# Layer 0, first mixing: unsplit rows times the unsplit mixing matrix, one accumulator bank

**Trace summary.** One profiled execution on the slowest core, in us unless ns is written; L12 is line 12 of the kernel. 1 busy time (PEld: TensorE's weight loads), 2 busy tenths in 40 slices (PEclk: granted clock), 3 DMA queues, 4 the chain that ended last, 5 costly groups with the idle time before them and its releaser, 6 DMA issues.

```text
span 2578.1 us, 47425 instructions
## 1 busy us (share of the span) xinstructions
PE 2540.5 (99%) x13346; PEld 2157.3 (84%) x13346; DVE 1806.5 (70%) x4206; ACT 1505.0 (58%) x2842; POOL 1632.1 (63%) x2535
## 2 busy tenths in 40 slices
PE   7999999999999999999999999999999999999999
PEld 6878888888888888888888888888888887888887
DVE  7777777777777676666666667767676677677776
ACT  5555555555555654545454546666666666676665
POOL 7577666667667653333334335776777778877777
PEclk9999999999999999999999999999999999999999
DMA  4111111111111321111111112222213223434443
GB/s 135 56 56 46 39 47 39 43 45 43 39 43 49 97 80 58 47 57 43 61 43 59 45 51 93 78 86 94 100 61 102 92 85 109 150 128 146 151 142 122
DMA packets 146773, 196.92 MB, mean 76 GB/s; under 512 B 55571, under 2 KB 56595, under 8 KB 146710
## 3 DMA queue, kind: packets, MB, share of 16 engines
q1 hardware_dynamic: 138560, 183.55, 21.7%
q10 hardware_dynamic: 8150, 12.61, 1.5%
HBM read 129.00 MB, written 67.11 MB: 76 GB/s over the span
## 4 chain that ended last, share of the span: by engine, by line
PE 70%; POOL 10%; issue 10%; DVE 6%; ACT 2%; DMA 1%; POOLq 0%; ACTq 0%; DVEq 0%
PE ps L729 20%; PE ps L731 19%; PE ps L730 19%; PE ps L746 6%; PE ps L782 3%; POOL w_lo L1849 3%; PE ps L749 2%; POOL x_res L1992 2%; POOL normed L1978 1%; POOL rstd L1882 1%; DVE stats L1533 1%; POOL row_lo L1849 1%; ACT wide L1060 1%; ACT w_hi L1063 1%; DVE wide L1619 0%
## 5 line engine op out<-in xcount | busy, mean ns | idle before, releaser
L729 PE MATMUL ps<-w_hi,col_hi 128*128 128x512 f32 (+1 forms) x2024 | 798.7, 395 | 3.9 <-DVE w_lo L1407 1.5
L731 PE MATMUL ps<-w_hi,col_lo 128*128 128x512 f32 (+1 forms) x2024 | 778.8, 385 | 0.0
L730 PE MATMUL ps<-w_lo,col_hi 128*128 128x512 f32 (+1 forms) x2024 | 777.1, 384 | 0.0
L731 PEld LDWEIGHTS ps<-w_hi,col_lo 128*128 128x128 f32 x2024 | 381.1, 188 | 77.9
L729 PEld LDWEIGHTS ps<-w_hi,col_hi 128*128 128x128 f32 x2024 | 381.5, 189 | 72.9 <-issue 3.1
L730 PEld LDWEIGHTS ps<-w_lo,col_hi 128*128 128x128 f32 x2024 | 382.3, 189 | 67.8
L729 PE MATMUL ps<-w_hi 128*128 128x512 f32 (+1 forms) x992 | 374.0, 377 | 11.2 <-DVE wide L1428 5.2
L1063 ACT ACTIVATE col_hi<-ps 128x512 fp32r<-128x512 f32 x456 | 262.8, 578 | 186.8 <-PE ps L749 124.1
L731 PE MATMUL ps<-w_hi,w_lo 128*128 128x512 f32 (+1 forms) x992 | 360.9, 364 | 0.0
L730 PE MATMUL ps<-w_lo,w_hi 128*128 128x512 f32 (+1 forms) x992 | 360.1, 363 | 0.0
L1849 POOL TENSOR_TENSOR row_lo<-normed,row_hi 128x512 fp32r<-128x512 f32 x160 | 207.5, 1297 | 181.7 <-ACT row_hi L1063 181.3
(11 more groups left out here) (204 smaller groups left out, 5268.8 us busy)
## 6 DMA issues: line engine op xcount, KB each, us to landing
out<-x_res SPq DMA_DIRECT2D x256, 256.0 KB, 2.0
x_in<-out SPq DMA_DIRECT2D x192, 256.0 KB, 2.8
x_res<-out SPq DMA_DIRECT2D x128, 256.0 KB, 4.4
x_in<-x SPq DMA_DIRECT2D x64, 256.0 KB, 2.6
adj_in<-adj_t SPq DMA_DIRECT2D x96, 64.0 KB, 2.3
raw<-wk ACTq DMA_DIRECT2D x14, 256.0 KB, 4.2
raw<-w ACTq DMA_DIRECT2D x12, 256.0 KB, 2.7
raw<-w0a ACTq DMA_DIRECT2D x8, 256.0 KB, 4.5
```

Source lines behind the costliest of these rows:

```text
L729: nc.tensor.matmul(out_ap, lhs_hi, rhs_hi, start=start, stop=False, **checks)
L730: nc.tensor.matmul(out_ap, lhs_hi, rhs_lo, start=False, stop=False, **checks)
L731: return nc.tensor.matmul(out_ap, lhs_lo, rhs_hi, start=False, stop=stop, **checks)
```

**Timings so far.**

- time, median of 3 runs: 2580.8 us (2578.23 to 2582.59)
- span of the profiled execution: 2578.1 us
- TensorE busy: 2540.5 us, 99% of the span
- VectorE / ScalarE / GpSimd busy: 1806.5 / 1505.0 / 1632.1 us
- TensorE busy in the first 40 us: 27.23 us
- TensorE busy in 320:360, 360:400, 400:440 us: 40.00, 39.64, 39.63 us
- granted TensorE clock in those stretches: 1.00

**Task.**

```python
h = jnp.maximum(_layernorm(x, axis=-1), 0.0)           # x: [128, 64, 512], adj: [128, 64, 64]
x = x + _L0_gnn_ref(h, adj, W1, b1, gamma, beta, W2, b2)

def hypergraph_conv(x, adj, W, b):
    H = (adj != 0)                                     # incidence
    w = adj.reshape(N, -1)[:, :C]                      # first row: hyperedge weights
    xw = x @ W.T
    Dn = 1 / (H @ w);  Be = 1 / H.sum(axis=1)
    m = Be[:, :, None] * (H^T @ xw)
    return Dn[:, :, None] * (H @ m) + b
def _L0_gnn_ref(x, adj, W1, b1, gamma, beta, W2, b2):  # 512 -> 1024 -> 512
    h = layer_norm(relu(hypergraph_conv(x, adj, W1, b1)), gamma, beta)
    return hypergraph_conv(h, adj, W2, b2) + x
```

**Patch.** For layer 0 the ReLU of the layer norm is no longer split into `row_hi` and `row_lo` for the first mixing. ScalarE copies M whole from the accumulator into `adj_in[:, t]` (over the adjacency, once `w_sum` has been made from it) before it makes `adj_hi`. Step `adj0` on TensorE is four fp32 matmuls, 128 columns each, into one bank. ScalarE copies the result in one piece; VectorE's addition goes in groups 2 to 15, and in groups 0 and 1 one subtraction stands for two operations. SyncE's load of the next `adj_in` waits for the last `adj0` matmul of the group rather than for `w_sum`. The lists of steps are the same.

```diff
@@ load_adj (SyncE)
                     if before == 0:
-                        sp.wait_ge(s0["w_sum"], groups_before)
+                        sp.wait_ge(s0["adj0"], groups_before * SLOTS)
@@ TensorE
+            def mix_whole(t, rows, across):
+                for k in range(KB):
+                    last = nc.tensor.matmul(ps[:, t, 0, k * P:(k + 1) * P], rows[:, k * P:(k + 1) * P], across,
+                                            start=k == 0, stop=True, skip_group_check=True)
+                return last
...
                 if name == "adj0":
-                    pe.wait_ge(s0["d_sum"], i)
+                    pe.wait_ge(s0["m_full"], i)
                     if not first(g):
                         pe.wait_ge(s["final"], i - SLOTS)
-                    pe.wait_ge(s["split_lo"], nl(0, g, t))
-                    mix_transposed(t).then_inc(s0["adj0"], 1)
+                    pe.wait_ge(s["norm"], nl(0, g, t))
+                    mix_whole(t, normed[:, t, :], adj_in[:, t, :]).then_inc(s0["adj0"], 1)
@@ ScalarE
                 if layer == 0 and not first(g):
                     act.wait_ge(s["resid"], i - SLOTS)
+                    act.wait_ge(s0["adj0"], i - SLOTS)
...
-                if name == "split":
-                    split(0, g, t)
                 if name == "hyp":
                     act.wait_ge(s0["hyp"], i)
+                    act.wait_ge(s0["w_sum"], g + 1)
+                    copy(adj_in[:, t, :], ps[:, t, 1, 0:P]).then_inc(s0["m_full"], 1)
...
-                        copy(blocks(wide[:, t, 0:F]), halves(t)[0]).then_inc(s0["adj0_half"], 1)
+                        copy(wide[:, t, 0:F], ps[:, t, 0, :]).then_inc(s0["adj0_full"], 1)
@@ VectorE
-                if name == "adj0hi":
-                    if seven(g):
-                        dve.wait_ge(s0["adj0_half"], i)
-                        V.tensor_tensor(blocks(wide[:, t, 0:F]), halves(t)[1], blocks(wide[:, t, 0:F]), ALU.add
-                                        ).then_inc(s0["adj0_full"], 1)
-                    else:
-                        dve.wait_ge(s0["adj0_hi"], i)
...
-                        low_part(t, wide[:, t, 0:F], s0["adj0_half"], i).then_inc(s0["adj0_lo"], 1)
+                if name == "adj0hi" and not seven(g):
+                    dve.wait_ge(s0["adj0_hi"], i)
+                    lo_of(col_lo[:, t, :], ps[:, t, 0, :], col_hi[:, t, :]).then_inc(s0["adj0_lo"], 1)
```

More of the change, by code:

```diff
@@ L415, in graph_stack @@
         s0 = sems("l0_", "inc w_sum w_hi w_lo size binc hyp m_hi d_sum d_pos degree "
-                         "adj0 adj0_half adj0_full adj0_hi adj0_lo corners relu2 stats2 moments2 deviation2 "
+                         "m_full adj0 adj0_full adj0_hi adj0_lo corners relu2 stats2 moments2 deviation2 "
                          "norm2 tra tra_hi tra_lo lina trb trb_hi trb_lo linb rowb_hi rowb_lo adjb "
@@ L790, in sevenths @@
                 if name == "p1":
+                    pe.wait_ge(s0["d_sum"], n(g, a))
                     pe.wait_ge(s0["adj0_lo"], n(g, a))
@@ L793, in sevenths @@
                 if name == "p2":
+                    pe.wait_ge(s0["d_sum"], n(g, b))
                     pe.wait_ge(s0["adj0_full"], nf(g, b))
@@ L823, in hyper @@
                 if name == "adj0":
-                    pe.wait_ge(s0["d_sum"], i)
+                    pe.wait_ge(s0["m_full"], i)
                     if not first(g):
                         pe.wait_ge(s["final"], i - SLOTS)
-                    pe.wait_ge(s["split_lo"], nl(0, g, t))
-                    mix_transposed(t).then_inc(s0["adj0"], 1)
+                    pe.wait_ge(s["norm"], nl(0, g, t))
+                    mix_whole(t, normed[:, t, :], adj_in[:, t, :]).then_inc(s0["adj0"], 1)
                 if name == "lin1":
+                    pe.wait_ge(s0["d_sum"], i)
                     pe.wait_ge(s0["adj0_lo"], i)
@@ L862, in gcn @@
                 if name == "adj0":
-                    pe.wait_ge(s["split_lo"], nl(1, g, t))
+                    pe.wait_ge(s["split_lo"], i)
                     pe.wait_ge(s1["asplit_lo"], i)
@@ L1114, in normalise @@
                     act.wait_ge(s["resid"], i - SLOTS)
+                    act.wait_ge(s0["adj0"], i - SLOTS)
                 if layer == 1 and first(g):
                     act.wait_ge(s["resid"], n(FULL, t))
+                    act.wait_ge(s0["adj0"], n(FULL, t))
                 if layer == 1 and not first(g):
-                    act.wait_ge(s["split_lo"], nl(layer, g, t) - SLOTS)
+                    act.wait_ge(s["split_lo"], i - SLOTS)
                 nc.scalar.activation((x_in if layer >= 2 else normed)[:, t, :], x_in[:, t, :], ACT.Relu, bias=shift[:, t:t + 1],
@@ L1124, in split @@
                 act.wait_ge(s["norm"], nl(layer, g, t))
-                if layer == 0 and not first(g):
-                    act.wait_ge(s0["adjb"], n(g, t) - SLOTS)
-                elif layer == 1 and first(g):
+                if first(g):
                     act.wait_ge(s0["adjb"], n(FULL, t))
-                elif layer == 1:
+                else:
                     act.wait_ge(s1["adj2"], n(g, t) - SLOTS)
@@ L1147, in hyper @@
                         act.wait_ge(s0["tra"], i - SLOTS)
-                        copy(blocks(wide[:, t, 0:F]), halves(t)[0]).then_inc(s0["adj0_half"], 1)
+                        copy(wide[:, t, 0:F], ps[:, t, 0, :]).then_inc(s0["adj0_full"], 1)
                     else:
-                        copy(blocks(col_hi[:, t, :]), halves(t)[0]).then_inc(s0["adj0_hi"], 1)
+                        copy(col_hi[:, t, :], ps[:, t, 0, :]).then_inc(s0["adj0_hi"], 1)
                 if name == "adj0c":
@@ L1373, in _ @@
                 hyper(0, "norm", t, n(0, t))
-                hyper(0, "split", t, n(0, t))
             for t in range(SLOTS):
@@ L1382, in _ @@
             hyper(0, "norm", 2, n(0, 2))
-            hyper(0, "split", 2, n(0, 2))
             hyper(0, "adj0", 1, n(0, 1))
@@ L1389, in _ @@
             hyper(0, "norm", 3, n(0, 3))
-            hyper(0, "split", 3, n(0, 3))
             split_weights(6)
@@ L1468, in hyper @@
                     V.reduce_sum(deg[:, D_SUM, t:t + 1], ps[:, t, 1, P:P + 2], AX_X).then_inc(s0["d_sum"], 1)
-                if name == "adj0hi":
-                    if seven(g):
-                        dve.wait_ge(s0["adj0_half"], i)
-                        V.tensor_tensor(blocks(wide[:, t, 0:F]), halves(t)[1], blocks(wide[:, t, 0:F]), ALU.add
-                                        ).then_inc(s0["adj0_full"], 1)
-                    else:
-                        dve.wait_ge(s0["adj0_hi"], i)
-                        if not first(g):
-                            dve.wait_ge(s0["tra"], i - SLOTS)
-                        low_part(t, wide[:, t, 0:F], s0["adj0_half"], i).then_inc(s0["adj0_lo"], 1)
+                if name == "adj0hi" and not seven(g):
+                    dve.wait_ge(s0["adj0_hi"], i)
+                    lo_of(col_lo[:, t, :], ps[:, t, 0, :], col_hi[:, t, :]).then_inc(s0["adj0_lo"], 1)
                 if name == "sums0":
@@ L1887, in split @@
             def split(layer, g, t):
-                pool.wait_ge(s["split_hi"], nl(layer, g, t))
+                pool.wait_ge(s["split_hi"], n(g, t))
                 lo_of(row_lo[:, t, :], normed[:, t, :], row_hi[:, t, :]).then_inc(s["split_lo"], 1)
@@ L2065, in _ @@
             hyper(0, "stats", 1, n(0, 1))
-            hyper(0, "split", 0, n(0, 0))
-            hyper(0, "split", 1, n(0, 1))
             hyper(0, "stats", 2, n(0, 2))
```

**Effect.** Slower: a run takes 0.65% more time than it did.

The kernel after the change takes 2596.29 us (median of 4 runs, 2594.93 to 2596.92), the kernel before 2579.91 us (median of 4, 2578.23 to 2582.59). The ratio is 1.0065, 95% interval 1.0052 to 1.0078: 16.4 us slower. The forecast was 2592 us, between 2578 and 2603.

A forecast was written before the change was run, and what follows sets the result against it. The prediction took TensorE to bound layer 0, with hardly a gap between starts. It summed 2580.8 + 15.6 (late adjacency load) - 3 (start) - 1 (mixing) to about 2592 us, range 2578 to 2603.

The forecast's parts named there:

- The mechanism: Layer 0, groups 2 to 14: adjacency load issued only after the last mixing, hprep ahead of s5, p3 late; 15.6 us lost.
- The term for one stall: TensorE ahead of p3, groups 2 to 14: stall of 1.3 us, 1.2 counted, 13 x 1.2 = 15.6 us.
- the later wait of 0.35 us on VectorE: Later in each group: a wait of 0.4 us that may shrink, hence 1.2 of 1.3 us counted per stall.
- The term for the mixing: Layer 0 mixing: a tile goes from 0.87 to some 0.85 us, saving about 1 us over 64 tiles.
- The term for the start: First 40 us, TensorE busy 27: removed splits and additions shorten only the start, an estimated 3 us saved.
- The other side named in the prediction: Layer 0: transfers land about a microsecond sooner, s5 in time, 0.4 us gaps close; about 2572 us; faster by over 0.2%: 0.14.

**Why the prediction was right, and which of its terms were mis-sized.**

The main cause of the slowdown is the late adjacency load ahead of VectorE's copy: with the load's wait alone changed, the kernel took 2603.62 us against 2580.08 before, and with the whole change but the load's first reader (`hprep` of the next group's first tile) moved behind two of VectorE's steps it took 2568.9 us instead of 2596.29.

**The mechanism** was forecast step by step: the two transfers can be issued only after the group's last mixing; VectorE works in order and has the next group's `hprep` ahead of `s5`, the copy that empties the bank for `p3`; TensorE has no slack, so each of 13 groups loses what `s5` is late. The trace shows it: the load issued at 304.51, VectorE idle 2.79 us on it, `p3` at 308.73 instead of 306.91. VectorE has 13 such waits.

**The term for one stall was too small.** The forecast took 1.3 us and counted 1.2, 15.6 us in all; measured are 26.5 us in all, by the distance of the two kernels that differ only in the place of `hprep` (865.9 against 839.4 us at the product for a vector in group 15). Groups 3 to 14 cost 2.01 us each. Group 2 cost 2.4 us; between 140 and 160 us the slower of the two kernels was granted a clock of 0.91 and the other 1.00, so that part is not the load's alone. The 2.01 us are made up as follows. By the trace the delay is 1.82 us where 1.3 was worked out. The load was taken to be issued right at the end of the mixing, but the trace has it 0.42 us after the start of the next matmul (304.09 to 304.51). From issue to first use it took 3.18 us (304.51 to 307.69), where the forecast had 3.0 us (0.7 us to the second transfer and 2.3 us to its landing). Other roundings of the forecast take back 0.1 us. After the gap the first matmul costs 0.33 instead of 0.23 us. That is 1.92 of the 2.01 us; the last 0.1 was not traced. And the later wait of 0.35 us on VectorE in each group, of which a part was to shrink, stayed: 12 times, 4.4 us before and 4.2 us with `hprep` moved. The Trainium skill, "DMA: Bandwidth & Descriptors", section "Anatomy of one DMA — SWDGE (gpsimd) path", gives a fixed cost of about 2.0 us for a transfer on another issue path than this one; the 2.3 us of these small transfers are of that size.

**The term for the mixing** was in the right direction and small as said. Before, 306.89 to 307.76 is 0.87 us; after, 303.28 to 304.09 is 0.81 us, and the matmul behind it is 0.31 instead of 0.29 us from its successor: about 0.04 us a tile, 2.6 us over 64 tiles, where 1 us was forecast. Eight records in 0.81 us are four fp32 products in two records each. The Trainium skill, "FP8 and Floating Point Precision", section "TensorE Precision Notes", says that true FP32 takes four passes. By that rule, 4 x 4 x 128 columns at one column per clock of 2.4 GHz make an estimate of 0.853 us; the 0.81 us of the trace are 5% below it, and with the 0.08 us by which the matmul behind is slower than the usual 0.23 they are 0.89 us, 4% above it.

**The term for the start was too small, and ended too early.** The forecast had 3 us in the first 40 us. The kernel after is indeed 3.5 us ahead at the product that sums the first vector (43.1 instead of 46.6 us). But the lead grew in groups 1 and 2 too: the first mixing for group 3 starts at 185.65 us before and at 175.97 us with `hprep` moved, 9.7 us earlier. The timeline of the kernel before, TensorE alone:

```profile
106.05 0.53 PE L729 MATMUL ps<-w_hi,col_hi 128*128 128x512 f32 x1 [0.72 <-DVE col_lo L1407]
106.39 0.62 PE L730 MATMUL ps<-w_lo,col_hi 128*128 128x512 f32 x1
106.81 0.63 PE L731 MATMUL ps<-w_hi,col_lo 128*128 128x512 f32 x1
...
145.18 0.35 PE L746 MATMUL ps<-adj_both,row_hi 128*128 128x256 f32 x1 [0.84 <-POOL row_lo L1849]
...
185.65 0.36 PE L746 MATMUL ps<-adj_both,row_hi 128*128 128x256 f32 x1 [1.03 <-POOL row_lo L1849]
```

The kernel with `hprep` moved:

```profile
175.97 1.05 PE L756 MATMUL ps<-adj_in,normed 128*128 128x128 f32 x8
```

The 9.7 us have three parts. The start gives 3.6 us (100.0 against 103.6 us at the second vector's product). Another 2.6 us are not a gain of the change that these runs can show: in the profiled execution of the kernel before, TensorE waited 0.72 us at 106.05, and then eight matmuls of 512 columns followed each other at 0.43 instead of 0.23 us. The granted clock was 0.83 between 100 and 110 us, so a part of that stretch ran at the lower level of 1.2 GHz. In the kernel with only the load's wait changed, the same instructions ran at 1.00 and without the wait, and the first mixing of group 2 started at 128.55 instead of 131.15 us. The last 3.5 us lie in the change from plain to seven products. The engines do have slack in the steady groups, as said, but not there: TensorE waited 0.84 and 1.03 us for GpSimd's low part of the rows, which is gone. The other 1.6 us were not followed up.

**Together,** two errors had opposite signs: +26.5 us instead of +15.6 for the load, and about -10 instead of -4 for the rest, which is what the measured +16.4 leaves. The measured +16.4 lies 5 us over the forecast +11.2 and inside its range, and that is in part luck: with the load's 26.5 us and the rest as forecast, the sum would have been 2603.3 us, just past the end of the range. The other side named in the prediction, about 2572 us if `s5` were in time, is close to what the two kernels without the gap measured (2568.9 and 2570.53 us), but their gain came from the start, groups 1 and 2 and the mixing, and not from the 0.35 us gap.

**The clock behind layer 0.** With `hprep` moved, the kernel is 12.0 us ahead of the kernel before at the vector product of group 15 (839.4 against 851.4 us), and loses 1.7 us of it behind that product (1728.4 against 1726.7 us to the end of the span). Between 2170 and 2180 us its granted clock was 0.83, that of the kernel before 1.00; ten microseconds at 0.83 instead of 1.00 make an estimate of 1.7 us. TensorE had stood idle for 2.55 us until 2171.41, and the matmuls of 256 columns from there on followed each other at 0.21 instead of 0.12 us. The kernel with only the load's wait changed took 1726.7 us as well, at 1.00 all the way from 2100 to 2300 us, and the one with the matrix in another place 1729.3 us, at 0.83. The kernel after took 1729.2 us, at 0.93 between 2185 and 2210 us. So in these five executions the lost time goes with the lower clock.

**Open:** what made the clock fall. Each kernel was profiled in a single execution. In the stretch behind layer 0 it fell in the three kernels with the fp32 mixing and not in the two with the split one, so it is not shown whether the change has a part in it; the kernel before had idle stretches there too (TensorE busy 7.69 of the ten microseconds from 2170 us) and kept 1.00. How the 3.5 us of groups 1 and 2 divide between the removed splits and the shorter way from the mixing to its copies was not tried apart either.

**What to carry to other kernels.**

When a buffer gets a second use, ask what now releases the load into it, how long that load takes from issue to its first reader, and what stands behind that reader on its in-order engine. A late load costs nothing as long as nothing urgent waits behind its reader: here moving one step of 0.28 us in one list turned a change that lost 0.65% into one that gains 0.46%. Work taken off an engine with slack pays in the start-up and where the pattern of the work changes, so look there and not only at the steady groups: here 3.6 us and 3.5 us. When two single executions are compared, look at the granted clock stretch by stretch first: one short stretch at the lower level, with the wait ahead of it, was worth 2.6 us, as much as the new mixing gained in all of layer 0.

**What the runs showed of the hardware.**

A tiny VectorE operation was held up by GpSimd, which is part of the shorter start. The kernel before, timeline of all engines at 8 us:

```profile
8.33 1.26 POOL L1849 TENSOR_TENSOR row_lo<-normed,row_hi 128x512 fp32r<-128x512 f32 x1
8.38 1.24 DVE L1407 TENSOR_TENSOR binc_w<-w_sum,binc_w 128x4 fp32r<-128x4 f32 x1
```

The kernel after, where the split is gone from GpSimd:

```profile
8.50 0.15 DVE L1414 TENSOR_TENSOR binc_w<-w_sum,binc_w 128x4 fp32r<-128x4 f32 x1
```

The same four columns take 1.24 us while GpSimd's subtraction runs from 8.33 to 9.59, and 0.15 us without it. A later operation of the same chain (L1460 before, 10.67) takes 0.63 us beside GpSimd's second subtraction (9.96 to 11.22), and 0.28 us without it. The chain reaches TensorE's first `hyp` at 10.39 instead of 11.65 us. The Trainium skill, "SBUF — State Buffer", section "Who interferes with whom", states that the port pair shared by the two engines is an exclusive lock, and that a VectorE operation with two SBUF inputs contends for it with a GpSimd operation that reads SBUF. With that rule, the trace of the first operation agrees: both its inputs, `w_sum` and `binc_w`, lie in SBUF.
